# Depthwise 3x3 convolution with predicted taps: one store per tile, and loads in the last batch as soon as a place is free

### Which function is being tuned?

```python
pooled = x.mean(axis=(2, 3))
t = relu(gamma * (pooled @ w1.T - running_mean) * rsqrt(running_var + EPS) + beta)
wt = (t @ w2.T + b2).reshape(b * DIM, 1, 3, 3) * MASK   # MASK: row 0, and row 1's left tap
out = conv(x, wt, padding=1, groups=b * DIM) + bias
```

### What does the change do?

Tiles below 148 are stored by one transfer of 1 MB, issued when the whole tile is done, where two of 512 KB were. In the last batch the load of tile 21 + j waits for tile 150 + j - 3, the one that last used its place, for j = 3 to 26; before, it waited for tile 150 + (j - 3) * 7 // 5. So 24 loads are spread over 24 tiles, where they were spread over 33.

```diff
 def late_turn(j):
-    return NT - TPB + DEAD + (j - LEAD) * 7 // 5
+    return NT - TPB + DEAD + j - LEAD
...
         def stores_of(k, n):
-            return sum(32 if m < FIRST_L else 16 for m in range(n) if out_place(m) == k)
+            return 16 * sum(out_place(m) == k for m in range(n))
...
             def store(n):
                 i = n % TPG
-                act.wait_ge(b_done, n + 1)
-                act.dma_start(out_g[n // TPG][:, i * FREE + AF:(i + 1) * FREE], out_buf(n)[:, AF:])\
-                   .then_inc(stored[n % OUT], 16)
-                act.wait_ge(done, n + 1)
-                act.dma_start(out_g[n // TPG][:, i * FREE:i * FREE + AF], out_buf(n)[:, 0:AF])\
-                   .then_inc(stored[n % OUT], 16)
+                if n < FIRST_L:
+                    act.wait_ge(done, n + 1)
+                else:
+                    act.wait_ge(z_added, n - FIRST_L + 1)
+                act.dma_start(out_g[n // TPG][:, i * FREE:(i + 1) * FREE], out_buf(n))\
+                   .then_inc(stored[out_place(n)], 16)
...
                 if n >= OUT:
-                    act.wait_ge(stored[n % OUT], 32 * (n // OUT))
+                    act.wait_ge(stored[n % OUT], stores_of(n % OUT, n))
...
-            def store_last(n):
-                i = n % TPG
-                act.wait_ge(z_added, n - FIRST_L + 1)
-                act.dma_start(out_g[n // TPG][:, i * FREE:(i + 1) * FREE], out_buf(n))\
-                   .then_inc(stored[out_place(n)], 16)
...
-                add_tap(rows(ob, RA, ROWS, 0, W - 1), rows(x_n, RA - 1, ROWS - 1, 1, W), n, 2).then_inc(b_done, 1)
+                add_tap(rows(ob, RA, ROWS, 0, W - 1), rows(x_n, RA - 1, ROWS - 1, 1, W), n, 2)
```

More of the change, by code:

```diff
@@ L205, in conv_kernel @@
         b_tap0 = sem("b_tap0")
-        b_done = sem("b_done")
         done = sem("done")
@@ L462, in _ @@
                     elif n - 2 >= FIRST_L:
-                        store_last(n - 2)
+                        store(n - 2)
                     continue
@@ L479, in _ @@
             for n in range(NT - 2, NT):
-                store_last(n)
+                store(n)
         @block.tensor
```

### What did one profiled run look like?

How to read it: one execution, slowest core, us unless ns; L and a number is a source line. 1 busy time by engine, 2 the same in 40 slices (tenths; PEclk the granted TensorE clock), 3 DMA queues, 4 the chain that set the end, 5 groups by cost and what they waited for, 6 DMA issues and landing times.

```text
span 1298.3 us, 8191 instructions
## 1 busy us (share of the span) xinstructions
PE 1008.7 (78%) x2542; PEld 454.2 (35%) x2542; DVE 915.5 (71%) x786; ACT 839.1 (65%) x835; POOL 190.4 (15%) x86
## 2 busy tenths in 40 slices
PE   0002998878888997887888899878789899988885
PEld 0001533433333543333343353333334345333332
DVE  0000567776787886777688777776677797999997
ACT  6878587723666777862466676774256674777774
POOL 0000000000000000000000000000000000799998
PEclk9999899999999999999899999999989998999998
DMA  8999799999999999999999999999999996699996
GB/s 356 421 411 423 274 424 419 421 425 424 413 414 419 385 387 424 425 417 423 424 415 417 381 367 425 423 413 424 425 416 417 420 409 230 252 424 425 427 425 281
DMA packets 94095, 517.62 MB, mean 399 GB/s; under 512 B 11138, under 2 KB 12034, under 8 KB 50020
## 3 DMA queue, kind: packets, MB, share of 16 engines
q1 hardware_dynamic: 45092, 315.76, 59.4%
q10 hardware_dynamic: 48960, 201.35, 37.8%
HBM read 315.74 MB, written 201.33 MB: 398 GB/s over the span
## 4 chain that ended last, share of the span: by engine, by line
DMA 57%; DVE 18%; PE 10%; ACT 7%; issue 4%; SPq 2%; ACTq 1%; POOLq 0%; DVEq 0%
DMA out_dram<-outs 50%; PE tile_ps L485 10%; DMA slots<-x_dram 7%; DVE outs L610 5%; DVE tile_ps L610 4%; ACT slots L381 3%; ACT outs L413 3%; DVE outs L613 2%; DVE slots L613 2%; SPq L301 2%; DVE outs L627 2%; DVE tile_ps L635 1%; ACT outs L412 1%; ACTq L386 1%; DVE outs L642 0%
## 5 line engine op out<-in xcount | busy, mean ns | idle before, releaser
L485 PE MATMUL tile_ps<-slots,mats 128*128 128x510 f32 (+3 forms) x2154 | 952.6, 596 | 141.3 <-DVE outs L627 120.8
L610 DVE SCALAR_TENSOR_TENSOR outs<-slots,taps,outs 128x1020 f32<-128x1020 f32 (+1 forms) x444 | 569.2, 1282 | 227.7 <-ACT outs L413 217.0
L485 PEld LDWEIGHTS tile_ps<-slots,mats 128*128 128x128 f32 x2154 | 406.7, 194 | 677.4 <-issue 671.9
L381 ACT ACTIVATE slots<-slots 128x2048 f32<-128x2048 f32 x192 | 364.3, 1898 | 26.0 <-DMA slots<-x_dram 26.0
L413 ACT ACTIVATE outs<-slots,bias_sb,taps 128x2040 f32<-128x2040 f32 x148 | 306.7, 2073 | 0.2
L412 ACT ACTIVATE outs<-bias_sb 128x8 f32<-128x8 f32 x148 | 31.7, 214 | 359.5 <-DMA out_dram<-outs 330.7
L627 DVE TENSOR_TENSOR outs<-outs,tile_ps 128x1024 f32<-128x1024 f32 x148 | 179.8, 1215 | 15.2 <-PE tile_ps L485 14.5
L354 POOL TENSOR_SCALAR_AFFINE_SELECT mats<-taps 128x128 f32<-128x128 f32 x34 | 13.6, 420 | 1077.7 <-PE tile_ps L485 574.3
L485 PE MATMUL tile_ps<-w_sb 128*48 128x144 f32 x144 | 25.6, 341 | 119.0 <-ACT slots L381 119.0
L366 POOL TENSOR_TENSOR outs<-outs,slots 128x1792 f32<-128x1792 f32 x23 | 92.1, 4004 | 21.6 <-DVE outs L613 21.1
L431 ACT ACTIVATE slots<-slots,bias_sb,taps 128x2040 f32<-128x2040 f32 x44 | 91.3, 2075 | 0.0
(11 more groups left out here) (34 smaller groups left out, 60.9 us busy)
## 6 DMA issues: line engine op xcount, KB each, us to landing
slots<-x_dram SPq DMA_DIRECT2D x300, 1024.0 KB, 10.1
out_dram<-outs ACTq DMA_DIRECT2D x296, 512.0 KB, 9.9
out_dram<-outs ACTq DMA_DIRECT2D x23, 1024.0 KB, 10.6
out_dram<-slots ACTq DMA_DIRECT2D x21, 1024.0 KB, 10.7
halo<-x_dram SPq DMA_DIRECT2D x12, 64.0 KB, 10.5
w_sb<-w_dram SPq DMA_DIRECT2D x2, 144.0 KB
w_sb<-w_dram SPq DMA_DIRECT2D x1, 72.0 KB
w_sb<-b_dram SPq DMA_DIRECT2D x2, 3.0 KB
```

What stands on the lines that cost most here:

```text
L381: act.activation(slot(s), slot(s), ACT.Copy, accum_out=to).then_inc(pooled, 1)
L485: return nc.tensor.matmul(out_ap, lhsT, rhs, start=start, stop=stop)
L610: return V.scalar_tensor_tensor(o, xr, tap(n, k), o, ALU.mult, ALU.add)
```

### What were the times without the change?

| | before |
|---|---|
| median of 3 runs | 1296.83 us |
| the profiled execution: its time / its span | 1300.08 / 1298.3 us |
| busy share TensorE, VectorE, ScalarE, GpSimd | 78%, 71%, 65%, 15% |
| moved by the queues | 517.62 MB, mean 399 GB/s |
| loads of tiles | 300 of 1024 KB, median 10.1 us from issue to landing |
| stores | 296 of 512 KB, median 9.9 us; 44 of 1024 KB, 10.6 and 10.7 us |
| granted TensorE clock, share of full speed | 0.972 |

### What did the forecast say?

The prediction took the memory queues to bound the kernel up to the last batch and VectorE in it; 1296.8 - 5 (store gain) + 12 (last-batch loss) = 1304 us, range 1291 to 1316.

### Did it help?

The edit saved 0.67% of the run time.

The changed kernel took 1286.24 us (median of 7 runs, 1283.34 to 1287.92) against 1295.57 us for the kernel before beside it (7 runs): a ratio of 0.9933, 95% interval [0.9909, 0.9957]. It is faster by 0.7%; the forecast was 1304 us, slower.

What follows compares the result with a forecast made beforehand.

Steps and rivals of the forecast that it cites:

- The size of the store gain: Up to the last batch: whole stores with 8 KB rows gain about half of 1.4% on some 800 us, 5 us.
- Two readings of the prediction: Last stage: whole stores move 426 GB/s; last batch: VectorE does 29 tiles in 120 us, 4.17 us a tile.
- loss in the last batch: Last batch: queues share 425 GB/s evenly, a store takes 4.95 us, 24 tiles lose 19 us; less 7, 12 us lost.
- A whole store comes hardly later: Up to the last batch: ScalarE issues stores after starting the next tile, when the upper half is mostly ready too.
- buffers and first loads together: Last batch: six output buffers hide a little and first loads fill a hole at 294 GB/s; 7 us taken off.
- The way to the other side: Whole kernel: 8 KB rows give 12 us, stores keep 251 GB/s, only loads queue up; 1285 us, chance of faster 0.17.

### Why was the prediction wrong?

**The main cause.** The kernel became faster because a whole-tile store moves rows of 8 KB, where a half-tile store moved rows of 4 KB. With whole-tile stores alone it took 1279.29 us against 1295.65 before (ratio 0.9876). Two transfers per tile, but of 8 KB rows, kept nearly all of it (1282.03 us); one transfer per tile with 4 KB rows lost it and more (1306.47 us). Up to the last batch the memory queues are the limit, so whatever they move faster is time: the three batches loaded while another is convolved move 386 MB in either kernel, at 409 GB/s before and 418 after, in 942.9 and 924.6 us.

**The size of the store gain is the step that failed.** The prediction read that the last stage, whose stores were whole already, moved 426 GB/s against 420 of the main stage, and counted only half of that 1.4% because the mix of loads and stores is another: 5 us over 800 us. The runs showed 16. The mix was no part of it: with the main stage's own mix, 53 MB loaded and 32 MB stored in 200 us, whole stores reach 427 GB/s. And the full rate is only about half of the gain. In three stretches of steady full load, 650 us together, the queues moved 273.0 MB before and 277.2 after; that rise from 420.0 to 426.5 GB/s is worth 650 x (1 - 420.0 / 426.5) = 9.9 us. The three batches gained 18.3 us between the two profiled runs (942.9 to 924.6 us), 16.4 against another profile with halved stores (940.9 to 924.6). The other 6 to 8 us lie largely around the changes of batch: from 730 to 800 us the queues moved 378 GB/s before and 404 after, from 130 to 190 us 343 and 357.

The time of the packets shows what the 18.3 us consist of. The three batches before (942.9 us; packets, MB, share of 16 engines; q1 loads, q10 stores):

```profile
q1 hardware_dynamic: 33039, 235.97, 61.1%
q10 hardware_dynamic: 41070, 149.57, 38.8%
```

and after (924.6 us):

```profile
q1 hardware_dynamic: 33121, 236.54, 61.5%
q10 hardware_dynamic: 20475, 149.13, 38.2%
```

Share times length is 365.8 us for the stores before and 353.2 after, 576.1 and 568.6 for the loads; the sum falls by 20.1 us, the stretch by 18.3, as the two shares add up to 99.7% after and 99.9% before. So 12.6 us are the stores' own packets. In the packet records of both traces the median store packet of 4 KB takes 159 ns and one of 8 KB 309 ns, so 8 KB cost 318 ns in two rows and 309 in one. The 7.5 us of the loads have another cause. Their median packet takes 309 ns before and after, as a store's of 8 KB does; but 887 of some 28,800 load packets took over 350 ns before and 408 after (1442 with one store per tile in rows of 4 KB), most of them around the changes of batch. The prediction had no term for these. With long rows a store of 1 MB lands in 9.1 us and not 12.4, output buffers come free sooner, ScalarE waits 235.5 us for them and not 330.7, and the load queue runs deeper: in the three batches a load takes 20.7 us to land where it took 9.7. That the deeper queue is what makes the long load packets rarer fits the numbers, but no run isolates it.

Two readings of the prediction were slightly off: the last stage moved 427 GB/s in the stretch it shows and 425 from 1140 to 1260 us, and 29 tiles in 120 us are 4.14 us each, not 4.17. Neither moves its sum by more than 2 us. Of the some 16 us between the change it forecast (7 us slower) and the measured one (9.3 us faster), some 11 come from the gain and some 6 from the loss in the last batch.

The Trainium skill ("DMA: Bandwidth & Descriptors", section "Why small descriptors are slow (HBM only)") gives a fixed overhead of about 3 cycles per packet beside one cycle per 32 bytes; by that page an estimate is 131 cycles for 4 KB and 259 for 8 KB, 1.1% less per byte. The trace agrees in direction and shows more: the stores' packet time per MB fell from 39.2 to 38.0 us, 3%.

**"A whole store comes hardly later" was too easy.** Its ground, that ScalarE issues a tile's store only after starting the next tile, is right in the steady state. But one late store with 4 KB rows was 11 us slower than two halves of which the lower may leave early (1306.47 against 1295.65 us). That kernel also put the halves of a tile at distant places of the output, so the part of the late issue isn't separated, and the cause of the 11 us stays open; its load packets took 583.9 us of the engines' time in the three batches, 7.8 more than before. With long rows the price, if any, is covered.

**The loss in the last batch: mechanism right, size off.** The prediction said that one load per tile would make the two queues share evenly and starve the stores, 19 us gross, 7 of them hidden, 12 lost. Measured: 6 us (the quicker loads alone took 1301.86 us, ratio 1.0049), and VectorE's last stage grew from 185.1 to 191.7 us there, and to 191.9 us under the whole change. The sharing is as predicted. From 1137 to 1162 us of the changed kernel the queues (packets, MB, share; q1 loads, q10 stores; then transfers with us to landing) show:

```profile
DMA packets 1463, 10.67 MB, mean 427 GB/s; under 512 B 160, under 2 KB 160, under 8 KB 160
q1 hardware_dynamic: 730, 5.33, 50.6%
q10 hardware_dynamic: 730, 5.33, 50.5%
slots<-x_dram SPq DMA_DIRECT2D x5, 1024.0 KB, 17.1
```

and before the change, from 1157 to 1182 us:

```profile
DMA packets 1473, 10.63 MB, mean 425 GB/s; under 512 B 175, under 2 KB 175, under 8 KB 175
q10 hardware_dynamic: 850, 6.19, 58.6%
q1 hardware_dynamic: 621, 4.43, 42.2%
```

Half of the bytes each, 730 packets each, where the paced loads left the stores 58% (6.19 of 10.63 MB). 5.33 MB in 25 us is a tile of 1.05 MB in 4.92 us, against the 4.21 that VectorE needs for one (185.1 us for 44 tiles before). The Trainium skill ("DMA: Bandwidth & Descriptors", section "Queues, rings and completion order") says that each engine goes round the queues that have work, a packet from each in turn; the trace agrees for rows of one length.

What was mis-sized is the buffering. Stores of that stage landed in 12 to 13 us around 1125 us, in 17 to 18 around 1150 and in 20 to 22 once VectorE was held up, so six output buffers swallowed some 9 us of lag, where the prediction took off 7 for buffers and first loads together. And the even split lasted only from about 1112 to 1220 us, 22 stores at 4.92 us: by an estimate from these rows 22 x 0.71 = 16 us of lag, of which 7 were left. VectorE waited 7.6 us for stores, all of it in ten waits between 1179 and 1224 us.

**The way to the other side.** The sentence for the opposite outcome gave 1285 us, and 1286 was measured, but half of its ground didn't hold: it let the stores keep their 251 GB/s beside the loads. They fell to 213. It was the gain that was larger, not the loss that vanished; with whole-tile stores and the loads left as they were the kernel took 1279.29 us, 7 us less still.

### To carry to other kernels

When the queues are the limit of a stage, compare the packet time per MB of transfers with different row lengths: a difference of 1 to 2% in the rate, at one and the same mix, is time over the whole stage (here 12.6 us in the packets of the stores), and the other queue's packets may gain beside it (7.5 us here). Don't discount such a difference because another stage has another mix before its packet times have been read per queue. Loads that are not urgent should be paced beside urgent stores: here a full load queue took half of the bandwidth (5.33 of 10.67 MB in 25 us) though its tiles were needed only 18 tiles later, and buffers cover that only for as long as they last.

### What was not expected of the hardware?

Rows of 8 KB are measurably cheaper than rows of 4 KB even at full load: 38.0 against 39.0 to 39.2 us of packet time per MB of stores. The median packets, 159 ns for 4 KB and 309 for 8 KB, give by an estimate 150 ns for every 4 KB and 9 ns for each packet. The loads' packet time per MB fell too, from 38.4 to 38.0 us (the same formula on 63.3% for 52.74 MB and 62.8% for 52.96 MB), but not because their packets cost less: the median stayed 309 ns, and the long ones became rarer. Splitting a store of 1 MB into two transfers with rows of the same length costs far less than halving the rows, 2.7 us in 148 tiles.
